# A two-expert feed-forward layer behind two graph layers: where the first matrices are held, and how the last stage's chunks are finished

## The chip, the core and the metric

The kernel runs on one core of one Trainium2 chip. Its engines work side by side, each through its own list of instructions in order: TensorE (PE in the profile, PEld its weight loads), VectorE (DVE), ScalarE (ACT), GpSimd (POOL) and SyncE (SP), whose list here only starts transfers. Semaphores order them against one another. The metric is the device time of one execution in microseconds (us), and what counts is the median over several executions.

## What is computed

The input is 3125 nodes of 256 features and 50,000 weighted edges. Four blocks each add their result to x: a graph attention layer, a feed-forward layer on half of the nodes, a graph sum with two 256 x 256 layers and batch norms, and the block that this change touches, a mixture of experts:

```python
xf  = layernorm(x)                                     # (3125, 256)
p   = softmax(rescaled softmax(mean(xf) @ Wr))         # 8 experts, one routing for all nodes
top_w, top_i = top_k(p, 2); top_w = softmax(top_w)
h   = gelu(xf @ W1[e] + b1[e])                         # W1[e]: 256 x 512, for the chosen two experts
y   = sum over the two of top_w * (h @ W2[e] + b2[e])  # W2[e]: 512 x 256
out = x + layernorm(y + xf) * gamma + beta
```

The routing is by the mean over all nodes, so all nodes go through the same two experts, and which two they are is known only when the kernel runs.

## The kernel before

The nodes lie in 25 tiles of 128 (NT); tile t of X is `X[:, t, :]`, 128 x 256 in float32, and the last tile holds 53 nodes. Five tiles make a chunk (TC = 5, NC = 5 chunks of CW = 640 nodes). The two chosen experts are treated as one layer of hidden width 1024: `w1s` holds their W1 side by side (128 x 2 x 1024), `w2s` their W2, `b1s` their biases, 8 columns of 128 (MH = 8).

**Routing.** After the second graph layer's results are added to X (L1744), VectorE takes each tile's statistics (L1193), and TensorE sums all nodes into the mean (L1133, 100 small matmuls). VectorE and ScalarE then work by turns through two softmaxes of 8 numbers and find the two largest (L1785, which writes `ri`, the experts' numbers). SP waits for `ri`, loads both numbers into registers (L472) and starts, one after the other, the transfers of W1 and b1 of the first expert, W1 and b1 of the second (L474, L477), and then of W2 and b2 (L480, L482). VectorE goes on to the softmax of the two weights (L1786), normalizes tiles 5 to 24 into XN (L1214; tiles 0 to 4 were done earlier), and then scales w2s by the weights (L1798) and sets Z = XN + the mixed b2 (L1799). TensorE spreads the two weights over the partitions (L1145), transposes chunk 0 (L870), and waits for all four transfers of W1 and b1 (L1154).

**The last stage.** For each chunk TensorE computes 16 groups of the hidden layer (L1162: one group is 128 hidden units by 320 nodes, two accumulating matmuls). ScalarE empties each group with a Gelu (L762) into `ht`; a group may begin when the Gelu of the group two before it is done. Then TensorE transposes the next chunk (L870) and makes the second product, five tiles of eight matmuls each (L1172); tile u waits until VectorE has taken tile u - 3 out of the same PSUM bank (`y_kept`, L1170). VectorE adds each tile to Z (L1805) and takes its statistics (L1193).

Finishing is done twice: once for chunks 0 to 3 together, and once for chunk 4. `finish` (L1812) turns the statistics into mean and variance, has ScalarE take a square root (`std`, L599: it loads ScalarE's Sqrt table first), takes the reciprocal (L1211), makes two passes over Z (L1229 with gamma, L1234 with beta) and adds the result into X (L1817). ScalarE's first square root stands in its list in the middle of chunk 4's Gelus (L758). SP stores chunks 0 to 3 with one transfer (L486) and chunk 4 with two: its four full tiles, and the 53 rows of the last tile (L488, L489).

Of the kernel before, what the change touches and what calls it, by code (L numbers as in the profile page):

```python
# [23 lines left out]
ALU = mybir.AluOpType  # L24
ACT = mybir.ActivationFunctionType
AX = mybir.AxisListType
ds = bass.ds

P = 128
N = 3125  # L30
# [46 lines left out]
MEANS = ((0, 3 * TC), (3 * TC, NT))  # L77
ROUNDS = 8
# [39 lines left out]
def build(nc, x, src, dst, edge_weight, g0_W, g0_as, g0_ad, g0_bias, g0_gamma, g0_beta, f0_wr, f0_br,  # L118
# [3 lines left out]
    with ctx:  # L122
# [15 lines left out]
        R1 = sb("R1", [P, NT * (MSG + HEADS)])  # L138
        R2 = sb("R2", [P, NT * MSG])
        R3 = sb("R3", [P, NT * MSG])  # L140
# [11 lines left out]
        b1s = sb("b1s", [P, MH])  # L152
        wext = sb("wext", [P, KD, MSG + HEADS])
# [122 lines left out]
        xts = [xt, R1[:, 0:KD * CW].rearrange("p (k c) -> p k c", k=KD)]  # L276
# [5 lines left out]
        pxt = [xt, xcf.rearrange("p (k c) -> p k c", k=KD)]  # L282
        same = [xcf[:, j * BATCH * P:(j + 1) * BATCH * P].rearrange("p (u e) -> p u e", u=BATCH) for j in range(2)]
# [50 lines left out]
        def posts_left():  # L334
# [15 lines left out]
            mcol_ready logit_done rexp_in rexp_out pair_ready pairw_ready wb_done expert_w1_in  # L350
# [44 lines left out]
        def _(sp):  # L395
# [74 lines left out]
            sp.dma_start(rows[:, BET, :], on_all(f1_beta)).then_inc(s["expert_b2_in"], 16)  # L470
            sp.wait_ge(s["pair_ready"], 2)
            chosen = [sp.value_load(ri[0:1, j:j + 1], min_val=0, max_val=EXPERTS - 1) for j in range(2)]  # L472
            for j, e in enumerate(chosen):
                sp.dma_start(w1s[:, :, j * FE:(j + 1) * FE],  # L474
                             f1_W1.rearrange("e (k p) f -> p (e k) f", p=P)[:, ds(e * KD, KD), :]).then_inc(s["expert_w1_in"], 16)
                with nc.allow_non_contiguous_dma(reason="a short vector, one feature on a partition"):
                    sp.dma_start(b1s[:, j * MH // 2:(j + 1) * MH // 2],  # L477
                                 f1_b1.rearrange("e (k p) -> p (e k)", p=P)[:, ds(e * (FE // P), FE // P)]).then_inc(s["expert_w1_in"], 16)
# [5 lines left out]
            sp.wait_ge(s["out_ready"], 1)  # L484
            early = (NC - 1) * TC
            sp.dma_start(nodes(out[0:early * P, :]), X[:, 0:early, :]).then_inc(s["stored"], 16)  # L486
            sp.wait_ge(s["out_ready"], 2)
            sp.dma_start(nodes(out[early * P:(NT - 1) * P, :]), X[:, early:NT - 1, :]).then_inc(s["stored"], 16)  # L488
            sp.dma_start(out[(NT - 1) * P:N, :], X[0:TAIL, NT - 1, :]).then_inc(s["stored"], 16)  # L489
            sp.wait_ge(s["stored"], 48)  # L490


# [1357 lines left out]
```

## Time and profile before

| | us |
|---|---|
| median of 3 executions | 1854.55 (1848.76 to 1858.76) |
| the profiled execution, its own time | 1853.04 |
| its span, first to last instruction | 1851.3 |

TensorE is busy for 1424.7 us of the span (77%), VectorE for 1050.1 (57%), ScalarE for 714.5 (39%), GpSimd for 1073.6 (58%). The graph layers, up to about 1612 us, are not touched by the change; routing and the last stage fill the rest, some 239 us. In views of the trace the times count from the start of the span. "L1162" is the line of the kernel that issued the instruction; a helper's line stands for all its callers. `out<-in` are the tiles written and read, "x64" is the number of instructions merged into one row, and in square brackets stands how long the engine was idle before them and who ended that. TensorE's float32 matmuls appear as two records each.

### The profile page before, as it was taken

What the parts mean: (1) busy time and instruction counts of PE and PEld (TensorE: products, weight loads), DVE (VectorE), ACT (ScalarE), POOL (GpSimd) and SP (SyncE); (2) the same over time, 40 slices, a digit from 0 to 9 for tenths busy, and PEclk for the clock granted to TensorE, in tenths of its full rate; (3) what the DMA queues carried; (4) which work ended last, traced back from release to release, by engine and by line L of the source; (5) the groups of instructions that cost most, each with busy time, mean ns of one, the idle gap of its engine ahead of it and who ended that gap; (6) DMA issues with size and microseconds to landing.
All of it is one profiled execution on the core that took longest, in us unless ns stands there. A gap on an engine that the chain in (4) does not pass through costs nothing.

```text
span 1851.3 us, 26913 instructions
## 1 busy us (share of the span) xinstructions
PE 1424.7 (77%) x6853; PEld 1175.8 (64%) x6853; DVE 1050.1 (57%) x4193; ACT 714.5 (39%) x2070; POOL 1073.6 (58%) x865
## 2 busy tenths in 40 slices
PE   2677888798887848987887878778666727779995
PEld 2566666677676636866666666667556625668874
DVE  6666787878888756555445445545544417640116
ACT  0345666576675731422422322332322214522231
POOL 1177777777777400788888888888888860000000
PEclk9878878877787869999999999899887867869998
DMA  4444444444444300566666666666666665010002
GB/s 150 152 121 120 128 120 123 119 122 130 120 122 119 91 0 1 66 71 70 72 72 71 70 71 72 71 72 72 71 71 71 71 101 178 0 52 1 1 0 70
DMA packets 122546, 151.48 MB, mean 82 GB/s; under 512 B 19197, under 2 KB 107139, under 8 KB 122404
## 3 DMA queue, kind: packets, MB, share of 16 engines
q0 software_dynamic: 80192, 111.01, 37.3%
q1 hardware_dynamic: 42212, 38.81, 6.6%
q8 instruction: 61, 1.00, 0.2%
q14 instruction: 81, 0.66, 0.1%
HBM read 76.58 MB, written 73.18 MB: 81 GB/s over the span
## 4 chain that ended last, share of the span: by engine, by line
issue 30%; PE 28%; DVE 16%; DMA 15%; POOL 4%; ACT 3%; DVEq 3%; SPq 1%; POOLq 0%; ACTq 0%
DMA sum<-R,rowid 10%; PE PS L993 8%; DVE R L1462 5%; PE PS L1162 4%; PE PS L1172 4%; POOL sum L586 3%; PE PS L1098 3%; DMA ht<-htab,gat 2%; DVE ht L1588 2%; PE PS L948 1%; PE PS L1133 1%; PE PS L1007 1%; PE PS L1086 1%; POOL ht L570 1%; PE PS L1019 1%
## 5 line engine op out<-in xcount | busy, mean ns | idle before, releaser
L586 POOL DMA_INDIRECT sum<-R,rowid x416 | 647.1, 1556 | 235.5 <-issue 108.0
L570 POOL DMA_INDIRECT ht<-htab,gat x416 | 412.8, 992 | 147.9 <-issue 107.0
L1086 PE MATMUL PS<-XN,R 128*128 x832 | 243.7, 444 | 174.7 <-ACT R L776 174.7
L993 PE MATMUL PS<-ht,R 128*128 128x260 f32 x832 | 284.8, 502 | 56.0 <-DVE ht L1588 55.4
L787 ACT ACTIVATE R<-PS 128x512 f32<-128x512 f32 x208 | 124.2, 597 | 520.4 <-DMA sum<-R,rowid 495.0
L1086 PEld LDWEIGHTS PS<-XN,R 128*128 128x128 f32 x832 | 172.8, 216 | 231.0 <-issue 204.8
L1616 DVE TENSOR_TENSOR xc<-PS,key 128x512 f32<-128x512 f32 x104 | 71.9, 692 | 353.8 <-PE PS L1037 353.8
L993 PEld LDWEIGHTS PS<-ht,R 128*128 128x128 f32 x832 | 198.4, 251 | 112.6 <-DVE ht L1588 74.2
L703 ACT ACTIVATE ht<-ht 128x64 f32<-128x64 f32 x832 | 209.9, 334 | 3.4
L1462 DVE TENSOR_TENSOR R<-PS,R 128x260 f32 x416 | 177.5, 427 | 29.0 <-PE PS L993 13.5
L948 PEld LDWEIGHTS PS<-qn,R 128*128 128x128 f32 x832 | 123.7, 219 | 17.0 <-issue 9.4
L1037 PEld LDWEIGHTS PS<-ident,key 128*128 128x128 f32 x832 | 127.9, 219 | 8.9 <-issue 0.4
L1037 PE MATMUL PS<-ident,key 128*128 128x128 f32 x832 | 125.9, 301 | 0.0
L1624 DVE TENSOR_SCALAR R<-iota,dloc,ewT 128x128 f32<-128x128 f32 x416 | 120.4, 395 | 0.0
L1619 DVE SCALAR_TENSOR_TENSOR R<-PS,key,lower 128x128 f32<-128x128 f32 x416 | 120.2, 345 | 0.0
L939 PE MATMUL PS<-ident,R 128*128 128x128 f32 x416 | 76.4, 313 | 54.2 <-DVE R L1450 53.0
L948 PE MATMUL PS<-qn,R 128*128 x832 | 115.9, 266 | 0.0
L1450 DVE TENSOR_SCALAR R<-iota,dloc 128x128 f32<-128x128 f32 x416 | 111.1, 295 | 8.4 <-DMA tiles<-ttab 8.4
L1070 PE MATMUL PS<-xc,R 128*128 128x128 f32 x832 | 114.0, 282 | 0.0
L1070 PEld LDWEIGHTS PS<-xc,R 128*128 128x128 f32 x832 | 106.5, 200 | 0.2
L698 ACT ACTIVATE ht<-ez 128x16 f32<-128x16 f32 x104 | 22.4, 215 | 203.9 <-DVE ez L1572 203.7
L1007 PE MATMUL PS<-R,w1s 128*128 128x320 f32 x320 | 96.6, 448 | 1.3 <-DVE X L1674 1.3
(302 smaller groups left out, 1978.2 us busy)
## 6 DMA issues: line engine op xcount, KB each, us to landing
sum<-zero SPq DMA_DIRECT2D x26, 384.0 KB
ht<-htab,gat POOLq DMA_INDIRECT x416
sum<-R,rowid POOLq DMA_INDIRECT x416, 3.8
R<-sum SPq DMA_DIRECT2D x9, 640.0 KB, 9.6
ht<-sum SPq DMA_DIRECT2D x6, 640.0 KB, 9.5
htab<-R SPq DMA_DIRECT2D x5, 650.0 KB, 7.0
X<-in_x_dram SPq DMA_DIRECT2D x1, 3072.0 KB
out_dram<-X SPq DMA_DIRECT2D x1, 2560.0 KB
```

The lines of the kernel that those rows point to most:

```text
L570: pool.indirect_dma_start(G[j][:, u, :], None, htab, bass.IndirectOffsetOnAxis(ap=gat[j][:, u:u + 1], axis=0)).then_inc(gathered[j], 16)
L586: pool.indirect_dma_start(sum1, bass.IndirectOffsetOnAxis(ap=rowid[b % RING][:, u:u + 1], axis=0), M[b % 2][:, u, :], None, compute_op=ALU ...
L703: last = act.activation(m, m, ACT.Copy, scale=G[j][:, u, D + h:D + h + 1])
L787: act.activation(M[h][:, u:u + 2, :], PS[:, 4 + u // 2, :].rearrange("p (u c) -> p u c", u=2), ACT.Copy).then_inc(s["sums_kept"], 1)
L948: mm = pe.matmul(PS[:, 2 + h, u * 2 * HEADS:(u + 1) * 2 * HEADS], node_edge[h][:, u, :], qn[:, ds(t[u], 1), :], start=True, stop=True)
L993: pe.matmul(PS[:, 4 + u, 0:MSG], edge_node[j][:, u, :], G[j][:, u, :], start=True, stop=True).then_inc(s["tile_summed"], 1)
L1037: mm = pe.matmul(PS[:, j % 2, u * P:(u + 1) * P], key[j][:, u:u + 1].to_broadcast([P, P]), ident[:, :], start=True, stop=True)
L1070: mm = pe.matmul(PS[:, 2 + h, u * P:(u + 1) * P], weight_node[h][:, u, :], same[h][:, u, :], start=True, stop=True)
L1086: mm = pe.matmul(sum_slot(u), node_src[h][:, u, :], XN[:, ds(t[u], 1), :], start=True, stop=True)
L1462: v.tensor_tensor(A[:, ds(t[u], 1), :], PS[:, 4 + u:5 + u, 0:MSG], A[:, ds(t[u], 1), :], ALU.add).then_inc(s["tile_added"], 1)
L1619: step(v.scalar_tensor_tensor(out=earlier[:, u, :], in0=PS[:, h, u * P:(u + 1) * P], scalar=key[j][:, u:u + 1], in1=lower[:, :], op0=ALU.i ...
L1624: mm = v.tensor_scalar(weight_node[h][:, u, :], iota[:, :], dloc[:, i:i + 1], ewT[:, i:i + 1], ALU.is_equal, ALU.mult)
```

## The change

All eight experts' W1 (4 MiB) and b1 are loaded into the chip before the routing is known: SP starts them as soon as the second graph layer's products are done, into `W1A`, which lies over R1 and the beginning of R2 (the three work areas become one tensor so that it can), and `b1a`. When `ri` is known, VectorE loads the two numbers into registers and copies each chosen expert's b1 and W1 from there to `b1s` and `w1s`, one expert before the softmax of the weights and one after it. TensorE waits for the first expert before group 0 and for the second before group 8; its small matmul that spreads the weights moves behind group 3 of chunk 0, and ScalarE's copy of the first transposed chunk stands ahead of the last routing Exp. The transposed chunks alternate between `xt` and `xc`, since R1 now holds W1A. SP starts only W2 and b2 after the routing.

In the last stage each of chunks 0 to 3 is finished by itself, its reciprocal root taken on VectorE (`slot_scales` and `slot_roots`, 18 small steps that stood in the kernel already). Chunk 4 is finished in three parts of 2, 2 and 1 tiles, with ScalarE's square root; the Sqrt table is loaded once, after the last Gelu. beta is added to X ahead (`add_beta`), so that a tile is finished by two instructions. Each part is stored by a transfer of its own, seven in all.

```diff
+OUTS = tuple((c * TC, (c + 1) * TC) for c in range(NC - 1)) + ((NT - 5, NT - 3), (NT - 3, NT - 1), (NT - 1, NT))
...
-        R1 = sb("R1", [P, NT * (MSG + HEADS)])
-        R2 = sb("R2", [P, NT * MSG])
-        R3 = sb("R3", [P, NT * MSG])
+        R = sb("R", [P, NT * (3 * MSG + HEADS)])
+        R1 = R[:, 0:NT * (MSG + HEADS)]
+        R2 = R[:, NT * (MSG + HEADS):NT * (2 * MSG + HEADS)]
+        R3 = R[:, NT * (2 * MSG + HEADS):NT * (3 * MSG + HEADS)]
+        W1A = R[:, 0:EXPERTS * KD * FE].rearrange("p (e f) -> p e f", f=FE)
...
+        b1a = sb("b1a", [P, EXPERTS * FE // P])
...
-        xts = [xt, R1[:, 0:KD * CW].rearrange("p (k c) -> p k c", k=KD)]
...
         pxt = [xt, xcf.rearrange("p (k c) -> p k c", k=KD)]
+        xts = pxt
...
             sp.dma_start(rows[:, BET, :], on_all(f1_beta)).then_inc(s["expert_b2_in"], 16)
+            sp.wait_ge(s["h2_done"], 4 * NC)
+            for k in range(KD):
+                sp.dma_start(W1A.rearrange("p (e k) f -> p e k f", k=KD)[:, :, k, :],
+                             f1_W1.rearrange("e (k p) f -> p e k f", p=P)[:, :, k, :]).then_inc(s["all_w1_in"], 16)
+            with nc.allow_non_contiguous_dma(reason="short vectors, one feature on a partition"):
+                sp.dma_start(b1a[:, :], f1_b1.rearrange("e (k p) -> p (e k)", p=P)).then_inc(s["all_w1_in"], 16)
             sp.wait_ge(s["pair_ready"], 2)
             chosen = [sp.value_load(ri[0:1, j:j + 1], min_val=0, max_val=EXPERTS - 1) for j in range(2)]
-            for j, e in enumerate(chosen):
-                sp.dma_start(w1s[:, :, j * FE:(j + 1) * FE],
-                             f1_W1.rearrange("e (k p) f -> p (e k) f", p=P)[:, ds(e * KD, KD), :]).then_inc(s["expert_w1_in"], 16)
-                with nc.allow_non_contiguous_dma(reason="a short vector, one feature on a partition"):
-                    sp.dma_start(b1s[:, j * MH // 2:(j + 1) * MH // 2],
-                                 f1_b1.rearrange("e (k p) -> p (e k)", p=P)[:, ds(e * (FE // P), FE // P)]).then_inc(s["expert_w1_in"], 16)
...
-            sp.wait_ge(s["out_ready"], 1)
-            early = (NC - 1) * TC
-            sp.dma_start(nodes(out[0:early * P, :]), X[:, 0:early, :]).then_inc(s["stored"], 16)
-            sp.wait_ge(s["out_ready"], 2)
-            sp.dma_start(nodes(out[early * P:(NT - 1) * P, :]), X[:, early:NT - 1, :]).then_inc(s["stored"], 16)
-            sp.dma_start(out[(NT - 1) * P:N, :], X[0:TAIL, NT - 1, :]).then_inc(s["stored"], 16)
-            sp.wait_ge(s["stored"], 48)
+            for n, (lo, hi) in enumerate(OUTS):
+                sp.wait_ge(s["out_ready"], n + 1)
+                if hi < NT:
+                    sp.dma_start(nodes(out[lo * P:hi * P, :]), X[:, lo:hi, :]).then_inc(s["stored"], 16)
+                else:
+                    sp.dma_start(out[lo * P:N, :], X[0:TAIL, lo, :]).then_inc(s["stored"], 16)
+            sp.wait_ge(s["stored"], 16 * len(OUTS))
...
-            def std(lo=0, hi=NT):
+            def std(lo=0, hi=NT, load=True):
...
-                act.preload_act_table(ACT.Sqrt)
+                if load:
+                    act.preload_act_table(ACT.Sqrt)
...
             def ffn():
                 act.preload_act_table(ACT.Gelu)
                 groups = 2 * MH
-                turned(0, "fx_read", "fx_ready", xts[0])
-                act.wait_ge(s["expert_w1_in"], 64)
                 for i in range(NC):
                     for g in range(groups):
-                        if g == groups // 2 and i == NC - 1:
-                            std(0, (NC - 1) * TC)
                         m, half = g // 2, g % 2
+                        if i == 0 and g % MH == 0:
+                            act.wait_ge(s["expert_w1_in"], g // MH + 1)
...
             act.activation(rt[:, 5, :], rt[:, 4, :], ACT.Exp, bias=r1[:, 1:2]).then_inc(s["rexp_out"], 1)
+            turned(0, "fx_read", "fx_ready", xts[0])
             act.wait_ge(s["rexp_in"], 3)
...
             ffn()
-            std((NC - 1) * TC, NT)
+            for n, (lo, hi) in enumerate(OUTS[NC - 1:]):
+                std(lo, hi, n == 0)
...
             mm.then_inc(s["logit_done"], 1)
-            pe.wait_ge(s["pairw_ready"], 1)
-            pe.matmul(PS[:, 6, 0:2], ones[0:1, :], rt[0:1, 9, 0:2], start=True, stop=True).then_inc(s["wb_done"], 1)
...
             turn_f(0)
-            pe.wait_ge(s["expert_w1_in"], 64)
             for i in range(NC):
                 pe.wait_ge(s["fx_ready"], i + 1)
                 for g in range(groups):
                     m, half = g // 2, g % 2
+                    if i == 0 and g % MH == 0:
+                        pe.wait_ge(s["expert_w1_in"], g // MH + 1)
+                    if i == 0 and g == MH // 2:
+                        pe.wait_ge(s["pairw_ready"], 1)
+                        pe.matmul(PS[:, 6, 0:2], ones[0:1, :], rt[0:1, 9, 0:2], start=True, stop=True).then_inc(s["wb_done"], 1)
...
             v.max_index(ri[:, :], rt[:, 7, :], rt[:, 6, :]).then_inc(s["pair_ready"], 1)
+            v.wait_ge(s["pair_ready"], 2)
+            v.wait_ge(s["all_w1_in"], 16 * 3)
+            e_regs = [v.alloc_register(f"dve_expert{j}") for j in range(2)]
+            v.load(e_regs, ri[0:1, 0:2])
+            chosen = [v.snap(r, min_val=0, max_val=EXPERTS - 1) for r in e_regs]
+
+            def take_expert(j):
+                link(v.tensor_copy(b1s[:, j * MH // 2:(j + 1) * MH // 2], b1a[:, ds(chosen[j] * (FE // P), FE // P)]))
+                v.tensor_copy(w1s[:, :, j * FE:(j + 1) * FE], W1A[:, ds(chosen[j] * KD, KD), :]).then_inc(s["expert_w1_in"], 1)
+
+            take_expert(0)
             softmax(3, 7, 8, 9, 2).then_inc(s["pairw_ready"], 1)
+            take_expert(1)
             apply(tile(X), tile(XN), TC, NT)
...
-            def add_y(i):
-                for u in range(TC):
...
+            def add_y(t):
+                u = t % TC
+                v.wait_ge(s["y_done"], t + 1)
+                v.tensor_tensor(Z[:, t:t + 1, :], PS[:, 5 + u % 3:6 + u % 3, 0:D], Z[:, t:t + 1, :],
+                                ALU.add).then_inc(s["y_kept"], 1)
+
+            def y_stats(t):
+                v.wait_ge(s["y_kept"], t + 1 + FREE)
+                v.bn_stats(st[:, t, :], Z[:, t, :]).then_inc(s["stat"], 1)
+
+            def add_beta(lo, hi):
+                x = X[:, lo:hi, :]
+                link(v.tensor_tensor(x, x, row(BET, hi - lo), ALU.add))
 
             def finish(lo, hi):
 
-                scales(lo, hi)
-                with v.Fori(lo // TC, hi // TC) as i:
-                    apply_affine(i, tile(Z))
-                v.tensor_tensor(X[:, lo:hi, :], Z[:, lo:hi, :], X[:, lo:hi, :], ALU.add).then_inc(s["out_ready"], 1)
-
-            with v.Fori(0, NC - 1) as i:
-                add_y(i)
-            finish(0, (NC - 1) * TC)
-            add_y(NC - 1)
-            finish((NC - 1) * TC, NT)
+                for t in range(lo, hi):
+                    link(v.scalar_tensor_tensor(out=Z[:, t, :], in0=Z[:, t, :], scalar=mean[:, t:t + 1], in1=rows[:, GAM, :],
+                                                op0=ALU.subtract, op1=ALU.mult))
+                    last = v.scalar_tensor_tensor(out=X[:, t, :], in0=Z[:, t, :], scalar=rstd[:, t:t + 1], in1=X[:, t, :],
+                                                  op0=ALU.mult, op1=ALU.add)
+                    if t < hi - 1:
+                        link(last)
+                last.then_inc(s["out_ready"], 1)
+
+            for n, (lo, hi) in enumerate(OUTS):
+                if n < NC:
+                    add_beta(n * TC, (n + 1) * TC)
+                for t in range(lo, hi):
+                    add_y(t)
+                    if n >= NC - 1:
+                        y_stats(t)
+                if n < NC - 1:
+                    for t in range(lo, hi):
+                        y_stats(t)
+                    stat_count[0] += hi - lo
+                    v.wait_ge(s["stat"], stat_count[0])
+                    slot_scales(lo, hi)
+                    slot_roots(lo, hi)
+                else:
+                    scales(lo, hi)
+                finish(lo, hi)
```

## Rows read from the trace of the kernel before

**Rows 1.** Chain that ended last, 1569 to 1852: start, length in us, what.

```profile
1569.53 24.27 PE PS L1098 x80
...
1642.96 4.92 DMA b1s<-in_L_ffn_b_dram
1647.93 20.00 PE PS L1162 x64
1667.93 1.09 PE PS L870 x10
1669.02 17.27 PE PS L1172 x80
1686.29 17.23 PE PS L1162 x64
```

**Rows 2.** Timeline of routing, 1635 to 1648: start, length, engine, line, operation.

```profile
1635.36 0.25 PE L1142 MATMUL PS<-wr,mcol 128*1 128x8 f32 x4 [0.58 <-DVE mcol L1761]
...
1638.31 0.30 ACT L851 ACTIVATE rt<-rt,r 1x8 f32<-1x8 f32 x1 [1.82 <-DVE r L1770]
...
1639.53 0.15 DVE L1785 FIND_INDEX8 ri<-rt 1x8 uint32<-1x8 f32 x1
...
1640.91 0.58 PE L1145 MATMUL PS<-rt,ones 1*128 1x2 f32 x2 [5.30 <-DVE rt L1774]
1640.99 6.55 DVE L1214 TENSOR_SCALAR XN<-X,mean,rstd  x20
...
1641.22 0.40 SPq L474 DMA_DIRECT2D w1s<-in_L_ffn_W_dram  x1
...
1641.42 2.40 PE L870 MATMUL PS<-ident,XN 128*128 128x128 f32 x10
...
1643.85 1.24 ACT L612 ACTIVATE xt<-PS 128x1280 f32<-128x1280 f32 x1 [2.31 <-PE PS L870]
```

**Rows 3.** Timeline of VectorE, 725 to 728.

```profile
726.60 0.48 DVE L1674 SCALAR_TENSOR_TENSOR X<-PS,wm,X 128x256 f32 x1 [0.63 <-DVE wm L1668]
```

**Rows 4.** Groups by line and shape, 1594 to 1852: busy us, mean ns of one.

```profile
L1229 DVE SCALAR_TENSOR_TENSOR R<-R,mean,rows 128x256 f32<-128x256 f32 x5 | 2.1, 478 | 0.1
...
L1798 DVE TENSOR_SCALAR w2s<-w2s,wexp 128x1024 f32<-128x1024 f32 x2 | 1.4, 752 | 0.0
```

**Rows 5.** Busy time by stretch; the last three columns: granted clock, DMA share, GB/s.

```profile
1527.00:1543.00 16.00, 8.38 (x32) 6.38 (x33) 12.29 (x9) 3.09 (x4) 0.00 (x0) 0.58 1.10 348
1600.00:1640.00 40.00, 30.31 (x153) 29.01 (x151) 23.27 (x74) 10.14 (x15) 0.00 (x0) 0.59 0.00 1
...
1648.00:1653.00 5.00, 5.00 (x10) 3.23 (x11) 1.14 (x3) 0.93 (x2) 0.00 (x0) 0.50 0.59 197
...
1848.50:1850.50 2.00, 0.00 (x0) 0.00 (x0) 0.00 (x0) 0.00 (x0) 0.00 (x0) 0.50 0.07 24
```

**Rows 6.** DMA view, 76.4 to 79, where 2,560 elements of 4 bytes are loaded.

```profile
DMA packets 2580, 0.03 MB, mean 13 GB/s; under 512 B 2558, under 2 KB 2580, under 8 KB 2580
```

**Rows 7.** Timeline of the last stage's end, 1760 to 1852.

```profile
1802.25 1.28 ACT L602 ACT_TABLE_LOAD   x1
...
1805.75 8.42 PE L1162 MATMUL PS<-xt,w1s 128*128 128x320 f32 x24 [1.93 <-ACT ht L762]
...
1814.78 10.63 PE L1172 MATMUL PS<-w2s,ht 128*128 128x256 f32 x48 [0.62 <-ACT ht L762]
...
1828.36 7.17 PE L1172 MATMUL PS<-w2s,ht 128*128 128x256 f32 x32 [2.95 <-DVE R L1805]
...
1835.91 1.72 DVE L1193 BATCH_NORM_STATS2 st<-R 128x6 f32<-128x256 f32 x5
...
1839.21 2.07 DVE L1229 SCALAR_TENSOR_TENSOR R<-R,mean,rows 128x256 f32<-128x256 f32 x5
...
1843.46 1.49 DVE L1817 TENSOR_TENSOR X<-R,X 128x1280 f32<-128x1280 f32 x1 [0.21 <-DVE R L1234]
...
1845.41 0.40 SPq L489 DMA_DIRECT2D out_dram<-X  x1
```

More of the change, by code:

```diff
@@ L349, in build @@
             rstd_ready drop_ready dropped_done bnv_ready bnstd_ready bn_ready back_done back_added mean_done
-            mcol_ready logit_done rexp_in rexp_out pair_ready pairw_ready wb_done expert_w1_in
+            mcol_ready logit_done rexp_in rexp_out pair_ready pairw_ready wb_done expert_w1_in all_w1_in
             expert_w2_in expert_b2_in w2_scaled out_ready stored held
@@ L1799, in _ @@
             link(v.tensor_tensor(Z, XN[:, :, :], row(B2R), ALU.add))
-            def add_y(i):
-                for u in range(TC):
-                    t = i * TC + u
-                    v.wait_ge(s["y_done"], t + 1)
-                    v.tensor_tensor(Z[:, ds(t, 1), :], PS[:, 5 + u % 3:6 + u % 3, 0:D], Z[:, ds(t, 1), :],
-                                    ALU.add).then_inc(s["y_kept"], 1)
-                for u in range(TC):
-                    t = i * TC + u
-                    v.wait_ge(s["y_kept"], t + (1 + FREE))
-                    stats(tile(Z), t)
```

## Prediction

> **What bounds the kernel now.** I read the chain that ended last first, because it says which engine sets the end in which stage. From 1647.93 us on it is TensorE almost without a break: chunk 0's first product takes 20.00 us, then a transpose of 1.09 and a second product of 17.27; from chunk 1 on the first product takes 17.23, so a chunk's period is 35.59 [rows 1]. Ahead of that stands a transfer, the second expert's b1, on which TensorE waited from its last transpose to 1647.93. So two things can be had: an earlier start of chunk 0, and whatever keeps TensorE, and after it the output, beyond four clean periods.
>
> The timeline of routing shows what the start hangs on. The experts' numbers are written at 1639.68 (1639.53 + 0.15), SP starts its first transfer only at 1641.22, and TensorE's first matmul follows 8.25 us after the numbers [rows 1, 2].
>
> The timeline of the end shows three more losses. In chunk 4 ScalarE stops its Gelus for two table loads and a root [rows 7]; TensorE waits 1.93 us for it, and some matmuls behind the pause run at half pace. From the start of the first product at 1793.05 (1686.29 and three periods) to that of the second at 1814.78 it takes 21.73 us, against 17.23 + 0.62 (the 0.62 is the wait for the last Gelu, which stays) [rows 1, 7]. Then the second product ends at 1835.53 instead of after 17.27 us, because VectorE, busy finishing chunks 0 to 3, hasn't emptied the PSUM bank: 20.75, of which 2.95 is one idle stretch [rows 7]. Last, 9.42 us pass from TensorE's end to the end of L1817 at 1844.95, and 6.35 more until the span's end, the stores [rows 7].
>
> **The start.** The four W1 and b1 transfers leave the path after the routing. In their place VectorE waits, loads two registers, copies b1 and copies W1.
> - Register load with address arithmetic: the first L1674 shows 0.63 us of idle VectorE behind an instruction it waited for, with one load of this kind in between [rows 3]. SP needed 1.54 for two separate loads and its first issue [rows 2]. One load instruction now fetches both numbers, but there are two addresses to work out: 0.9, nearer the VectorE row.
> - b1 copy, 128 x 4, and its wait: 0.2, as the smallest VectorE steps here take 0.15 plus the wait.
> - W1 copy, 128 x 1024 within SBUF: 0.75 like L1798, which has that shape and one source [rows 4]. If a copy through a register address went at the pace of L1817 (1280 columns in 1.49 us [rows 7]) it would be 1.2.
> - Signal to TensorE: 0.05.
>
> Sum 1.9 us: the start moves from 1647.93 to 1641.6, **-6.35** (bounds: 0.63 + 0.2 + 0.75 + 0.05 gives -6.6, 1.54 + 0.2 + 1.2 + 0.05 gives -5.3). This holds only if nothing else is late. The transposes no longer stand behind L1145 and can follow L1142 (1635.6): 2.40 us at the low clock, to 1638.1. ScalarE copies them after its second Exp (1638.6) in 1.24 us: 1639.9, before 1641.6 [rows 2]. Behind VectorE's wait stand the softmax of the weights (some 1.3 us), the second copy (0.95) and 20 normalizations (6.55 [rows 2]); they end near 1650.5, and W2's scaling and Z near 1660, while the second product can't begin before 1641.6 + 21.4 = 1663. The second expert is copied by 1644, and group 8 comes some 10 us after the start. Gelu's table load of 1.28 ends near 1643.5, before the first group does.
>
> The matmul that spreads the weights now stands in the run of matmuls: 0.51 us at the low clock from its start to the next one's [rows 2], about half behind group 3, where chunk 0 has its full clock: **+0.3** (0.1 to 0.5).
>
> Is W1A there in time? TensorE's second graph layer (L1098) ends at 1593.8 [rows 1]. 4.19 MB at the 348 GB/s of the sums' load take 12.05 us; with 0.8 until data flows, 1606.7 [rows 5]. The DMA engines otherwise stand still from 1600 to 1640 [rows 5]. Behind it comes b1a: 4,096 packets of 4 bytes. The fast bound is 2,558 such packets in 2.6 us, 1.0 ns each [rows 6]: 4.2 us. The slow bound takes the whole 4.92 us of the second b1 load, issue to landing with two W1 transfers around it, for its 512 packets: 9.6 ns, 39 us [rows 1]. So it lands between 1613 (with 2 us of completion) and 1646; VectorE asks at 1639.7. I take the fast one, because rows 6 show such packets alone; cost 0, hidden behind statistics and mean, but up to 6.4 at the slow bound.
>
> The Trainium skill speaks against this transfer: "DMA: Bandwidth & Descriptors" (Rules for kernel authors) says that a strided last dimension makes one descriptor per element, and its section on measured bandwidth puts a floor of about 10.5 ns on a packet. By that page 4,096 packets are an estimated 43 us, the landing is at 1650, VectorE is 10 us late and the time would come out near 1844.5. Rows 6 show ten times that pace with the engines side by side, so here I hold with the trace.
>
> **Chunk 4.** Its two table loads and the root in mid-product go, since chunks 0 to 3 take their roots on VectorE: 21.73 - 17.85 = **-3.88**. The work that held VectorE goes into the gaps of chunks 0 to 3, so the second product takes 17.27: 20.75 - 17.27 = **-3.48**. What VectorE does instead, per chunk: add_beta 1.5, five additions 2.1, five statistics 1.7, 18 small steps at 0.2 = 3.6, ten linked steps of 0.52 = 5.2 (0.48 [rows 4] and the wait); 14.1 in a period of 35.59. About 12 of it falls between one chunk's last tile and the next chunk's first, which are 22 us apart. So it costs TensorE nothing; uncovered it would be 10 us a chunk.
>
> **The tail.** Counted from the start of chunk 4's second product, VectorE can take its tiles at 3.8, 7.2, 10.7, 14.1 and 17.6 (the pace of 3.45 a tile). The part of tiles 22 and 23 is the one that matters: addition to 14.5 (0.38 from TensorE's end to the statistics in the last tile [rows 7]), statistics to 15.0 (0.41, 1.72 for five overlapped [rows 7]), scales with ScalarE's root 1.58 (end of the statistics at 1837.63 to 1839.21 [rows 7]) to 16.6, four linked steps of 0.52 to 18.7. Tile 24 waits for that: addition and statistics to 19.6, scales to 21.1, two steps to 22.2. TensorE ends at 17.27, so 4.93 us remain behind it, where it was 9.42 to the end of L1817: **-4.5** (the earlier parts end before they disturb it; 0.5 either way for the linked steps).
>
> The last store is 53 rows. In the profile its data ran alone at 24 GB/s for two microseconds [rows 5], and from its issue at 1845.41 to the end it took 5.9 us, part of it behind the store of 512 KB. That one is gone; tiles 22 and 23 left 3.5 us earlier. From the part's end: 0.8 until data flows, 2.1 of data, 0.5 to 1 for completion, some 0.4 at the span's end: 4.2, against 6.35: **-2.15** (from 3.4, if data flows sooner, to 6.35).
>
> **Sum.** -6.35 + 0.3 - 3.88 - 3.48 - 4.5 - 2.15 = -20.1. The profiled execution (1853.04, its span 1851.3) becomes 1833.0; it lies 1.5 below the median shown, so against 1854.55 I predict **1834.5**.
>
> **Rivals.**
> - *VectorE is held by the 4-byte packets.* Everything behind its wait shifts: TensorE's start one for one. By the slow bound 6.4 us late, 1841; by the page's floor 1844.5. For it: no row shows 4,096 of them. Against: rows 6. Chance 0.08.
> - *The clock doesn't follow.* The granted clock is 0.5, that is 1.2 GHz, from the mean's matmuls up to 1653 [rows 5], 5 us into chunk 0, and chunk 0 pays 20.00 - 17.23 = 2.8 for it. I assume again 5 us. Should it rise at 1653 as before although matmuls start at 1641.6, 6.3 us more at half pace lose 3.2: 1837.7. For it: transposes and first product now have a gap of 3.5 us between them, hardly shorter than before (4.1). Chance 0.09.
> - *Slower.* The same wait, if the packets cost over 13 ns: 53 us of packets bring the landing to 1659.7, 20 us after VectorE asks, and all is lost; at 20 ns (82 us) VectorE is 49 us late and it would be 1883. Nothing in the rows speaks for it but that this size isn't shown. Chance 0.03.
> - *The forecast*, with its bounds: 0.80.
>
> **How the numbers follow.** The forecast's own range is 1832 (start -0.3, store -0.8, tail -0.5, wait) to 1839 (start +1.05, wb +0.2, store +2.15, tail +0.5). The executions shown spread from 5.8 below to 4.2 above their median, so 1829 below. Above it takes in the clock and the slow bound of the packets with some spread: 1843. Outside are the worst packets and rare spreads, under 2 in 10. About 0.5%, 9.3 us here, is what a measurement of this kernel can tell from no change: faster means under 1845.3. Forecast, clock and most of the first rival: 0.90; the rest of that rival, 0.07 with an odd spread; slower 0.03.
>
> **What would show it.** Start: first L1162-type matmul near 1641.6 with VectorE's copy as releaser, copy of W1 near 0.75, all_w1_in never the last to come. Clock: first product of chunk 0 near 20.3. Chunk 4: no pause between the Gelus, products of 17.2 and 17.3. Tail: last tile's two steps end 5 us behind TensorE, last store's end 4.2 after. I am wrong if VectorE waits on the b1a transfer, if its register load takes several us, or if the last store isn't shorter.

## The result and the profile after

The changed kernel takes 1830.12 us (median of 4 executions, 1827.36 to 1835.3), the kernel before 1855.19 (4 executions): a ratio of 0.9886, interval 0.9866 to 0.9906. The forecast was 1834.5 with 1829 to 1843. The profiled execution took 1831.44 with a span of 1829.7, against 1853.04 and 1851.3 of before: 21.6 us less, where the sum said 20.1.

The experts' numbers (`ri`) are written anywhere from 1634.43 to 1642.25 us in the twelve profiles of this document; most of that spread lies in the graph layers, whose work the change leaves as it was. So stages are compared below from the moment when these numbers are written (the end of FIND_INDEX8) to the end of the span: 211.6 us before (1639.68 to 1851.3), 190.3 after.

Routing after, from the timeline (start, length, engine, line, operation, and in brackets how long the engine was idle and who ended it):

```profile
1594.64 1.00 SPq L477 DMA_DIRECT2D R<-in_L_ffn_W_dram  x2
1595.69 3.09 SPq L480 DMA_DIRECT2D b1a<-in_L_ffn_b_dram  x1
...
1635.25 2.40 PE L875 MATMUL PS<-ident,XN 128*128 128x128 f32 x10
...
1638.22 1.21 ACT L617 ACTIVATE xt<-PS 128x1280 f32<-128x1280 f32 x1
...
1639.24 0.15 DVE L1791 FIND_INDEX8 ri<-rt 1x8 uint32<-1x8 f32 x1
1640.15 0.17 DVE L1799 COPY b1s<-b1a 128x4 f32 x1 [0.76 <-DVE ri L1791]
1640.49 0.69 DVE L1800 COPY w1s<-R 128x1024 f32 x1 [0.17 <-DVE b1s L1799]
...
1641.33 5.93 PE L1168 MATMUL PS<-xt,w1s 128*128 128x320 f32 x16 [3.68 <-DVE w1s L1800]
```

Read against [rows 2]: TensorE's first product follows the numbers by 1.94 us (1639.39 to 1641.33) instead of 8.25, and its releaser is VectorE's copy of W1. The bracket of the b1 copy names the numbers and no transfer: the early loads were there. The view of the tile b1a gives its transfer 14.4 us from issue to landing, so it lands at 1610.1, 29 us before VectorE asks.

The clock, from the busy time by stretch (the last three columns are granted clock, DMA share and GB/s):

```profile
1639.00:1642.00 3.00, 0.67 (x2) 0.51 (x3) 1.61 (x9) 0.97 (x3) 0.00 (x0) 0.50 0.00 1
1642.00:1644.00 2.00, 2.00 (x5) 1.34 (x4) 1.80 (x7) 1.14 (x2) 0.00 (x0) 0.50 0.89 290
1644.00:1646.00 2.00, 2.00 (x8) 1.34 (x7) 2.00 (x7) 0.95 (x2) 0.00 (x0) 0.97 0.71 222
```

It is at 0.50, 1.2 GHz, until about 1644.1: 2.8 us into chunk 0, where it was 5 us before [rows 5]. The last stage's end after, from the timeline again:

```profile
1785.65 17.39 PE L1168 MATMUL PS<-xt,w1s 128*128 128x320 f32 x64
...
1791.17 0.48 DVE L1836 SCALAR_TENSOR_TENSOR R<-R,mean,rows 128x256 f32<-128x256 f32 x1
...
1796.27 1.48 DVE L1831 TENSOR_TENSOR X<-X,rows 128x1280 f32<-128x1280 f32 x1
...
1803.62 1.28 ACT L607 ACT_TABLE_LOAD   x1
1803.65 17.53 PE L1178 MATMUL PS<-w2s,ht 128*128 128x256 f32 x80 [0.62 <-ACT ht L765]
...
1822.05 0.42 DVE L1822 TENSOR_TENSOR R<-PS,R 128x256 f32<-128x256 f32 x1
...
1824.85 0.48 DVE L1838 SCALAR_TENSOR_TENSOR X<-R,rstd,X 128x256 f32<-128x256 f32 x1
1825.36 0.29 SPq L493 DMA_DIRECT2D out_dram<-X  x1
```

Against [rows 7]: chunk 4's two products are unbroken (64 and 80 records, one row each); only the wait of 0.62 for the last Gelu stays. VectorE's ten steps for chunk 3 begin at 1791.17, and with beta added for chunk 4 it is done by 1797.75, 10 us before chunk 4's first tile. From its last step at 1825.33 it is 4.37 us to the end. The stretches of that store show one row again as thin as in [rows 5]:

```profile
1827.00:1829.00 2.00, 0.00 (x0) 0.00 (x0) 0.00 (x0) 0.00 (x0) 0.00 (x0) 0.50 0.06 19
```

A DMA share of 0.06 is one engine of sixteen.

### The profile page after: what moved, and what is told of

Read it like the earlier page. It is cut to its first block, busy times and chain, and to the rows that moved or that the text cites. A ratio compares the mean times of both kernels' runs of the same rounds, so it can differ in the third digit from the quotient of the medians.

```text
span 1829.7 us, 26895 instructions
## 1 busy us (share of the span) xinstructions
PE 1423.5 (78%) x6853; PEld 1174.2 (64%) x6853; DVE 1072.0 (59%) x4279; ACT 711.2 (39%) x2069; POOL 1071.2 (59%) x865
## 4 chain that ended last, share of the span: by engine, by line
issue 31%; PE 30%; DVE 15%; DMA 12%; POOL 4%; ACT 3%; DVEq 3%; SPq 1%; POOLq 0%; ACTq 0%
DMA sum<-R,rowid 9%; PE PS L998 9%; DVE R L1468 5%; PE PS L1168 5%; PE PS L1178 5%; POOL sum L590 3%; PE PS L1103 3%; DVE ht L1594 2%; DMA ht<-htab,gat 2%; PE PS L1012 1%; PE PS L1138 1%; PE PS L1091 1%; PE PS L953 1%; DVEq L1468 1%; POOL ht L574 1%
## 5 line engine op out<-in xcount | busy, mean ns | idle before, releaser
L1091 PE MATMUL PS<-XN,R 128*128 x832 | 248.3, 450 | 171.3 <-ACT R L779 171.1
L1024 PE MATMUL PS<-w2s,ht 128*128 128x256 f32 x400 | 97.0, 386 | 0.0
## 6 DMA issues: line engine op xcount, KB each, us to landing
R<-in_L_ffn_W_dram SPq DMA_DIRECT2D x2, 2048.0 KB, 10.4
```

Of the source, the lines that this page charges most:

```text
L1091: mm = pe.matmul(sum_slot(u), node_src[h][:, u, :], XN[:, ds(t[u], 1), :], start=True, stop=True)
```

## The experiments

Each ratio is against executions of the kernel before taken on the same chip (medians 1851.82, 1851.94 and 1851.66 in the three batches).

**Half of the change: the early W1 alone.** Finishing and stores as before, all else as in the change.

```diff
-            for n, (lo, hi) in enumerate(OUTS):
-                if n < NC:
-                    add_beta(n * TC, (n + 1) * TC)
...
+            with v.Fori(0, NC - 1) as i:
+                add_y(i)
+            finish(0, (NC - 1) * TC)
+            add_y(NC - 1)
+            finish((NC - 1) * TC, NT)
```

> Only the first half of the change: all eight W1 loaded ahead and the chosen two copied by VectorE; the last stage is finished as before (chunks 0 to 3 together, chunk 4 in one part, two roots on ScalarE). Theory (the terms add up, each in its own place): the first product starts some 1.9 us after the experts' numbers instead of 8.25, the small matmul in the stream costs 0.3, the low clock at the start of chunk 0 is worth 0 to 1 us either way; the span falls by 6 to 7 us against the kernel before, ratio 0.9965 (0.996 to 0.997), and chunk 4 still takes 21.7 us to its second product and 20.75 for it. Rival (the early start is given back, and all of the gain is the finishing): no difference, ratio 1.000. Rival (half of the gain or more is the start): ratio below 0.994.

Measured 1848.02 us, ratio 0.9983 (0.9973 to 0.9993). From the numbers to the end it is 207.9, only 3.7 less than before and not the 6 to 7 expected, although the first product starts 1.93 us after the numbers and chunk 4 stands 6.1 us earlier (147.2 after the numbers, before 153.4). The timeline of this kernel, a row of its chain (the start of chunk 4) and its stretches show where it went:

```profile
1637.11 0.15 DVE L1792 FIND_INDEX8 ri<-rt 1x8 uint32<-1x8 f32 x1
...
1639.19 6.76 PE L1169 MATMUL PS<-xt,w1s 128*128 128x320 f32 x16 [3.68 <-DVE w1s L1801]
...
1797.20 6.73 PE L1169 MATMUL PS<-xt,w1s 128*128 128x320 f32 x24 [1.93 <-ACT ht L767]
...
1819.40 1.08 DVE L1824 TENSOR_TENSOR R<-PS,R 128x256 f32<-128x256 f32 x3
...
1819.87 9.48 PE L1179 MATMUL PS<-w2s,ht 128*128 128x256 f32 x32 [4.70 <-DVE R L1824]
```

```profile
1784.50 8.63 PE PS L1169 x32
```

```profile
1817.00:1820.00 3.00, 0.13 (x1) 0.13 (x1) 3.00 (x3) 0.00 (x0) 0.00 (x0) 0.63 0.00 0
1820.00:1823.00 3.00, 3.00 (x7) 2.40 (x8) 0.48 (x2) 0.00 (x0) 0.00 (x0) 0.50 0.86 288
1823.00:1826.00 3.00, 3.00 (x12) 2.53 (x11) 0.06 (x1) 0.00 (x0) 0.00 (x0) 0.74 1.04 348
```

The row of before to set beside the three additions at 1819.40:

```profile
1827.88 1.08 DVE L1805 TENSOR_TENSOR R<-PS,R 128x256 f32<-128x256 f32 x3
```

VectorE's finish of chunks 0 to 3 hangs on ScalarE's root in mid-chunk. It reaches chunk 4's tiles 34.9 us after the chunk's start, and 34.83 before (1793.05 to 1827.88), so it came earlier together with the chunk. In this execution the first product behind the root kept its clock (24 records in 6.73, before 8.42 [rows 7]), so TensorE came sooner to the same wait: 4.70 us instead of 2.95. Up to the end of that wait the early start is whole: the last 32 records begin 182.6 us after the numbers, before 188.7. Behind it the clock was at 0.50, and they took 9.48 instead of 7.17. What is missing is this low clock. By the times of all executions the early start alone is worth 3.1 us (1.3 to 5.0), also less than expected; whether the clock was low at that place in the other executions, and whether the longer pause made it so, isn't shown.

**The other half: the chunks alone.** W1 and b1 by transfers after the routing, as before; finishing and stores as in the change.

```diff
-            sp.wait_ge(s["h2_done"], 4 * NC)
...
+            for j, e in enumerate(chosen):
+                sp.dma_start(w1s[:, :, j * FE:(j + 1) * FE],
...
```

> Only the second half of the change: chunks finished one by one, the last in three parts, seven stores; W1 and b1 of the chosen experts still come by transfers after the routing. Theory: the first product starts 8.25 us after the experts' numbers as before, chunk 4 takes 17.85 us to its second product and 17.3 for it, VectorE's last step ends 4 to 5 us after TensorE, the store takes 4.3; together 14 us less than before, ratio 0.9925 (0.991 to 0.9935). Rival (the two halves need each other, since VectorE has less room ahead of chunk 0 without the early start): less than 10 us, ratio above 0.9945.

Measured 1838.94 us, ratio 0.9936 (0.9922 to 0.9950), just above the range that the theory gave. A row of its timeline, and rows of its chain:

```profile
1634.28 0.15 DVE L1786 FIND_INDEX8 ri<-rt 1x8 uint32<-1x8 f32 x1
```

```profile
1643.13 19.28 PE PS L1163 x64
...
1787.54 17.24 PE PS L1163 x64
...
1805.38 14.09 PE PS L1173 x64
```

From the numbers to the end 197.1, 14.5 less than before; the terms for chunk 4, tail and store add up to 14.0. Chunk 4's first product takes 17.84 us to the start of the second. The first product of chunk 0 starts 8.70 us after the numbers and takes 19.28 (before 8.25 and 20.00). The halves give 3.7 + 14.5 = 18.2, the whole 21.3. Of the 3.1 between them 2.4 is what chunk 4 lost in the run of the first half, and 0.45 the later start in the run of the second. So these profiles put the difference down to low clock and a later transfer; that one half needs the other for its worth isn't shown.

**Chunk 4 finished in one part.**

```diff
-OUTS = ... + ((NT - 5, NT - 3), (NT - 3, NT - 1), (NT - 1, NT))
+OUTS = ... + ((NT - 5, NT),)
...
-                    sp.dma_start(out[lo * P:N, :], X[0:TAIL, lo, :]).then_inc(s["stored"], 16)
+                    sp.dma_start(nodes(out[lo * P:(NT - 1) * P, :]), X[:, lo:NT - 1, :]).then_inc(s["stored"], 16)
+                    sp.dma_start(out[(NT - 1) * P:N, :], X[0:TAIL, NT - 1, :]).then_inc(s["stored"], 16)
```

> The changed kernel with its last chunk in one part of five tiles (its four full tiles and the 53 rows stored by two transfers as before); everything else is as changed. Theory (the parts take VectorE's work out of the end): behind the last tile's statistics stand scales of 1.6 us and ten steps of 0.52 instead of two, so VectorE ends 8 us after TensorE rather than 4.5, and the store of 512 KB with the 53 rows behind it takes 6.3 us rather than 4.4; 5.5 us longer than the changed kernel, ratio to the kernel before 0.9915. Rival (the parts' own costs, three times the scales with ScalarE's root, eat what they save; the gain was the removal of the old two passes): within 1.5 us of the changed kernel, ratio 0.989.

Measured 1839.82 us, ratio 0.9935 (0.9921 to 0.9948); 196.6 us from the numbers to the end, 6.3 more than the change in its first profile and 5.9 more than in its second (below). Rows of its chain, then of its timeline:

```profile
1641.39 0.16 DVE ri L1792
...
1643.47 6.78 PE PS L1169 x16
```

```profile
1806.65 17.53 PE L1179 MATMUL PS<-w2s,ht 128*128 128x256 f32 x80 [0.62 <-ACT ht L766]
...
1826.59 0.48 DVE L1837 SCALAR_TENSOR_TENSOR R<-R,mean,rows 128x256 f32<-128x256 f32 x1
...
1831.28 0.48 DVE L1839 SCALAR_TENSOR_TENSOR X<-R,rstd,X 128x256 f32<-128x256 f32 x1
1831.79 0.37 SPq L493 DMA_DIRECT2D out_dram<-X  x1
1832.20 0.40 SPq L494 DMA_DIRECT2D out_dram<-X  x1
```

Ten linked steps stand behind the statistics here, two in the change. The last step ends 25.1 us after the second product's start instead of 21.7, and then two stores take 6.3 us to the end (1831.76 to 1838.1), as before the change. From the second product's start to the end it is 31.45 us against 26.05: the parts are worth 5.4, where the theory said 5.5. The rest of the 6.3 and 5.9 is the clock at the start of chunk 0, whose first 16 records took 6.78 here and 5.93 and 6.31 in the two profiles of the change.

**The price of 4-byte packets: eleven more b1 loads.** Eleven copies of the b1 load go to unused space ahead of the real one.

```diff
+                for j in range(11):
+                    sp.dma_start(b1x[:, j, :], f1_b1.rearrange("e (k p) -> p (e k)", p=P)).then_inc(s["all_w1_in"], 16)
...
-            v.wait_ge(s["all_w1_in"], 16 * 3)
+            v.wait_ge(s["all_w1_in"], 16 * 14)
```

> The changed kernel with the transfer of all experts' b1 (4,096 packets of 4 bytes) made twelve times, eleven of them into unused space, VectorE waiting for all; the output is that of the changed kernel. In the changed kernel the one such transfer lands some 4.5 us behind W1, 29 us before VectorE asks. Theory (packets of 4 bytes cost 1.1 ns each with 16 engines at work, and VectorE's wait passes on one for one what is late): twelve need 54 us, land near 1660 in the profile, VectorE waits 20 us, the span is 1850 and the time about that of the kernel before, ratio 0.999 (0.996 to 1.003). Rival (transfers side by side share their fixed costs, so that twelve cost little more than one): ratio 0.989. Rival (10 ns a packet): over 450 us longer.

Measured 1830.19 us, ratio 0.9894 (0.9877 to 0.9910), the change's own time, so the first theory's landing near 1660 is wrong. Rows of its timeline:

```profile
1590.70 35.96 SPq L482 DMA_DIRECT2D R<-in_L_ffn_b_dram  x11
1626.70 2.56 SPq L483 DMA_DIRECT2D b1a<-in_L_ffn_b_dram  x1
1636.28 0.17 DVE L1802 COPY b1s<-b1a 128x4 f32 x1 [0.76 <-DVE ri L1794]
```

Eleven issues take 35.96 us; one of them, behind the transfers of W1, took 9.62, and the median is 2.55. The last transfer lands 6.5 us after its issue, at 1633.2: 2.3 us before the numbers are there. The packets are faster than the 1.0 ns of [rows 6]: between 1603 and 1631 the DMA view counts 44,534 at a DMA share of 0.88, 0.63 ns each over all engines, so 4,096 of them cost about 2.6 us in sequence. The rival's ratio came, but not for its reason: each transfer still costs its 2.6 us, and they end before VectorE asks.

**Nineteen more b1 loads.** The same edit with 19, so that the wait must come.

> As with twelve transfers of all experts' b1, now twenty, nineteen of them into unused space; the output is that of the changed kernel. With twelve the last landed 42.5 us after the first was issued, 2 us before VectorE asked, one each 3.27 us. Theory (VectorE's wait passes on one for one what lands late): twenty land some 69 us after the first issue, 25 us after VectorE asks; the first product starts 27 us after the experts' numbers instead of 1.9, and the time is 25 us above the changed kernel, ratio to the kernel before 1.002 (0.999 to 1.005). Rival (SP's list of issues is what costs: W2's and b2's transfers stand behind it, and Z and the second product wait for them rather than the first): the first product starts on time, and the loss shows at the second product, under 10 us, ratio below 0.994.

Measured 1850.30 us, ratio 0.9991 (0.9975 to 1.0007). Rows of its timeline:

```profile
1652.29 2.38 SPq L483 DMA_DIRECT2D b1a<-in_L_ffn_b_dram  x1
...
1659.27 0.17 DVE L1802 COPY b1s<-b1a 128x4 f32 x1 [19.16 <-DMA b1a<-in_L_ffn_b_dram]
...
1660.45 3.95 PE L1171 MATMUL PS<-xt,w1s 128*128 128x320 f32 x8 [22.08 <-DVE w1s L1803]
```

Now the bracket names the transfer. VectorE is 18.4 us late (19.16 less the usual 0.76), and the time from the numbers to the end is 208.9, 18.2 above the change's 190.7 below: the wait passes to the end one for one. So the slower rival had its mechanism right; with one load the wait is 29 us away. The theory's 25 us was too much, since it took 3.27 us for each transfer: the twenty issues take 59.3 us, one of 9.64 among them, and the median of the nineteen is 2.52.

**Roots on ScalarE.** Chunks 0 to 3 are still finished one by one, but ScalarE takes their roots, in mid-product of the chunk after.

```diff
+                        if g == groups // 2 and i:
+                            std((i - 1) * TC, i * TC)
...
-                    slot_scales(lo, hi)
-                    slot_roots(lo, hi)
-                else:
-                    scales(lo, hi)
+                scales(lo, hi)
```

> The changed kernel with the roots of chunks 0 to 3 taken on ScalarE again, each in the middle of the next chunk's Gelus (two table loads and a root, four times), and the reciprocal on VectorE; chunks are still finished one by one. Theory (the stop of the Gelus holds TensorE 1.9 us a time, and the low clock behind the pause takes up to 1.7 more): 7.7 to 15 us longer than the changed kernel, ratio to the kernel before 0.993 to 0.997. Rival (the two PSUM banks and the faster pace behind the pause absorb it, and VectorE's blocked list was the cost): within 3 us of the changed kernel, ratio 0.989 to 0.990.

Measured 1843.41 us, ratio 0.9949 (0.9924 to 0.9974). Rows of its chain, chunk 1 and chunk 2:

```profile
1682.25 8.63 PE PS L1170 x32
...
1691.45 1.28 ACT L607
1693.06 1.28 ACT L767
1694.36 0.54 ACT ht L767
1694.94 8.42 PE PS L1170 x24
...
1734.40 6.73 PE PS L1170 x24
```

Chunk 1's first product takes 21.11 us instead of 17.23, as chunk 4's did before: the pause, and 24 records at 8.42 with the clock at 0.50 for about 3.4 us behind it. In chunks 2, 3 and 4 the same pause is followed by 6.73 at full clock, 2.2 us lost in each. The four add up to 10.4; from the numbers to the end it is 201.1, 10.5 above the 190.7. The 18 small steps on VectorE are what spares this.

**The gap filled.** 15 idle transposes, whose results nobody reads, stand between chunk 0's transposes and its first product, in TensorE's gap.

```diff
+FILL = 15
...
             turn_f(0)
+            for j in range(FILL):
+                pe.transpose(PS[:, 5, 0:P], XN[:, j % TC, 0:P], ident[:, :])
```

> The changed kernel with 15 more transposes of tiles of chunk 0 into an unused bank, behind chunk 0's own: they fill the 3.7 us in which TensorE stands still before the first product, and nobody reads them. Theory (the low clock at the start of chunk 0 is the pause ahead of it): the first product runs at the full clock from its first matmul or soon after, 17.3 to 18 us with the small matmul in it instead of 19.4 to 20.2; 2 us shorter than the changed kernel, ratio to the kernel before 0.9880. Rival (the clock rises a fixed time after the first product begins, whatever the transposes do): the first product takes 19.4 to 20.2 us, ratio 0.989.

Measured 1832.72 us, ratio 0.9890 (0.9870 to 0.9910), which alone tells nothing from the change. A row of its timeline and one of its stretches:

```profile
1641.93 4.72 PE L1171 MATMUL PS<-xt,w1s 128*128 128x320 f32 x16 [1.31 <-DVE w1s L1803]
```

```profile
1641.00:1642.00 1.00, 0.07 (x1) 0.10 (x1) 0.88 (x3) 0.00 (x0) 0.00 (x0) 1.00 0.00 0
```

The clock is at full speed when the first product starts, and its first 16 records take 4.72 instead of 5.93. From the numbers to the end: 189.1. The theory has the gap lower the clock, and that isn't what the trace shows: in the change the clock is at 0.50 in the stretch from 1616 to 1635 already, well before the gap, and here it rises at about 1639.6, inside the idle transposes, and stays up over the 1.31 us of idle that are left. Whether the shorter gap alone would do it wasn't tried.

**The last store divided: 48 rows and 5.**

```diff
-                    sp.dma_start(out[lo * P:N, :], X[0:TAIL, lo, :]).then_inc(s["stored"], 16)
+                    sp.dma_start(out[lo * P:lo * P + 48, :], X[0:48, lo, :]).then_inc(s["stored"], 16)
+                    sp.dma_start(out[lo * P + 48:N, :], X[48:TAIL, lo, :]).then_inc(s["stored"], 16)
```

> The changed kernel with the last store, 53 rows, split into 48 and 5 rows. Theory (the 53 rows go one after the other through one DMA engine, at 20 to 24 GB/s for 2.1 to 2.8 us, while 48 rows are shared by all 16): the end comes 1 to 1.4 us earlier, counted from VectorE's last step: 3.0 to 3.4 us instead of 4.4. Rival (the fixed cost of a store, and a second issue, make up the 4.4): no difference or 0.4 us longer. By the times alone neither can be told.

Measured 1832.16 us, ratio 0.9887 (0.9864 to 0.9909), no difference by the medians. By the profile there is one: 2.0 us from the first of these two issues to the end (1828.36 to 1830.4), where the one store took 4.34 (1825.36 to 1829.7). From VectorE's last step it is 2.1 us, where the theory gave 3.0 to 3.4: by the DMA views the data took about 2.9 us in the one store and 0.5 in the two, more than the 1 to 1.4 us that it took off. A stretch of it:

```profile
1829.00:1829.60 0.60, 0.00 (x0) 0.00 (x0) 0.00 (x0) 0.00 (x0) 0.00 (x0) 0.60 0.31 87
```

The Trainium skill has the reason in "DMA: Bandwidth & Descriptors", section "Why a DMA increments its semaphore by 16 and not by 1": a transfer is spread over the largest number of engines up to 16 that divides its slowest dimension. By that page 53 rows go through one engine and 48 through sixteen. The trace agrees: a DMA share of 0.06 and 19 GB/s for the 53 rows, 0.31 and 87 GB/s for the divided ones, with 0.64, the work of ten engines, in the busiest tenth of a microsecond.

**The change again, and both finds together.** Run side by side.

> The changed kernel once more, as the measure for the run beside it: ratio 0.988 to 0.9895. From the experts' numbers to the end of the span 190.5 to 191.5 us; the first 16 records of chunk 0's first product anywhere from 5.9 us (as in its first profile) to 7.0 us (as in the run with the divided store), by when the clock rises.

> The changed kernel with both finds together: 15 idle transposes in TensorE's gap ahead of chunk 0, and the last store divided into 48 and 5 rows. If the two are independent, as they lie 180 us apart, the first 16 records of chunk 0 take 4.7 us and the time from the last store's first issue to the end is 2.0 us: from the experts' numbers to the end 186.8 us, about 4 us less than the changed kernel run beside it, ratio 0.9863. The rival, an earlier start that VectorE or the clock takes back at the end, as where the early first matrices stood alone: over 188.5 us, ratio 0.9875 or more.

The change: 1833.56 us (1830.26 to 1834.61, 6 executions), ratio 0.9906 (0.9889 to 0.9922), 190.7 from the numbers to the end (1641.53 to 1832.2), its first 16 records in 6.31 us. The two finds together: 1825.74 us (1824.63 to 1830.28, 5 executions), ratio 0.9874 (0.9855 to 0.9894), and 186.8 from the numbers to the end (1636.06 to 1822.9), as the first theory said. Rows of its timeline:

```profile
1638.00 4.72 PE L1172 MATMUL PS<-xt,w1s 128*128 128x320 f32 x16 [1.28 <-DVE w1s L1804]
...
1820.82 0.34 SPq L494 DMA_DIRECT2D out_dram<-X  x1
1821.20 0.36 SPq L495 DMA_DIRECT2D out_dram<-X  x1
```

The two effects are independent, and nothing takes them back: 190.7 - 186.8 = 3.9, of which 1.6 is the first product and 2.3 the store. Between the two profiles another 5.5 us lie ahead of the numbers (1641.53 and 1636.06), in layers that are the same in both; the rest of the 7.8 between the medians is put down to that, but only one execution of each was traced. By its median this is the fastest version of the study; its interval still overlaps that of the change.

## Why the prediction was right

Each step of the sum had its mechanism, and most had their size.

| step | forecast, us | measured, us |
|---|---|---|
| numbers to first product | 1.9 | 1.94 |
| matmul of the weights | +0.3 | +0.31 |
| chunk 0's first product, the matmul included | 20.3 | 19.36; 19.74 in the second profile, up to 20.43 in others |
| chunk 4's first product to the second's start | 17.85 | 17.84 |
| second product's start to VectorE's last step | 22.2 | 21.68 |
| last step to the end | 4.2 | 4.37 |

- *The start.* The register wait was 0.76, the b1 copy 0.17 with another 0.17 of wait behind it, W1's copy 0.69: the row of [rows 4] was the right one, and a copy through a register address cost no more. Transposes and ScalarE's copy were done at 1639.43, 1.9 us before they were needed.
- *The 4-byte packets.* This was the widest choice, 4.2 against 39 us for one transfer, and the likelier end was right: about 2.6 us each where transfers stand in sequence (0.63 ns a packet), and in the change the landing at 1610.1, three us ahead of the earliest forecast. The floor of about 10.5 ns that the prediction took from the Trainium skill ("DMA: Bandwidth & Descriptors", section "Bandwidth") was measured there with 64 packets issued from GpSimd; for these packets from SP's queue it does not hold. Had the slower rival's price been true, its consequence would have been too: with twenty transfers each microsecond of VectorE's wait came out at the end.
- *The clock.* The forecast carried the 5 us of low clock over to the new start. The principle held, and the rival in which the clock stays low until 1653 is refuted (full from 1644.1); the size varied from one execution to the next. The first 16 records took 5.93, 6.29, 6.31, 6.76, 6.78, 6.79 and 7.00 us in seven profiles with the same code up to there and the same gap of 3.7 us, and 4.72 with the gap filled. The forecast of 20.3 for this product lies inside what these seven make of it, 19.36 to 20.43, near the slow end; that the change's first profile had the fastest of them is luck, and it is 0.94 of the 1.2 us by which the span from the numbers to the end beats the sum.
- *Chunk 4.* Both halves of the explanation were tested alone: with roots on ScalarE 2.2 to 3.9 us come back in each chunk that has one, and without the finish by chunks the pause before the second product's last tiles stays (4.70 us in the run of the early W1 alone).
- *The tail.* Finishing in parts is worth 5.4 us by the run that undoes it. Against the kernel before, which also made two passes, the terms for tail and store promised 6.65 and brought 7.0: from the second product's start to VectorE's last step it was 30.17 and is 21.68, of which the pause was to give 3.48, and the store went from 6.35 to 4.37. The last tile ended 0.5 us earlier than forecast: its addition began 18.40 us after the second product's start instead of 18.7, and from there to the end of its two steps it took 3.28 instead of 3.5.
- *The store.* 4.37 against 4.2. The forecast took the one thin stream at 24 GB/s as given; it need not be.

The sum then closes: -20.1, less 0.94 for the clock and 0.52 for the tail, plus 0.04 and 0.17 for start and store, is -21.35, and from the numbers to the end it was -21.3. The median of 1830.12 is 4.4 below the forecast; 1.25 of that are these terms in the traced execution, the rest is within the spread of the stage ahead of the routing. The second batch of executions of the same kernel gave 1833.56, 0.9 below the forecast.

What the prediction did not allow for is that the clock behind a pause comes and goes, in chunk 4 as well as at the start. The start with the small matmul was booked at 6.05; alone it brought 3.7, because in that execution the last 32 records of chunk 4 ran at low clock behind a pause of 4.70 us. In the whole change that pause is gone, and the gain stays. This is read from a single profile of each half; that the early start alone gives less than 6 us is shown by eleven executions, that it always loses it in this place isn't.

## What to carry to other kernels

Before a gain at the start of a stage is booked, follow the second chain (here VectorE's finish, which reaches the last chunk's tiles 34.9 us after that chunk's start whatever the start was) and see whether it moves with the start; then look at the pauses behind it, since the clock may fall there and take a part of the gain. Where a choice is known only at run time, loading all alternatives early cost nothing here, because the transfer engines stood idle and the last load landed 29 us before it was needed; with nineteen loads more it cost 18 us. The later copy on chip is priced by the nearest copy of the same shape. Look at the last transfer by its DMA share: 0.06 means one engine works, and dividing the rows can bring it down by half.

## What the runs showed of the hardware

- 4-byte packets in the queue that SP feeds took 0.63 ns each over all engines, at a DMA share of 0.88, once W1 was in (eleven more b1 loads; the same 0.63 with nineteen). SP was held by each issue of 4,096 of them for 2.2 to 3.5 us, and for 9.6 by the one in each of the two runs that stood behind W1; issues and packets move at about one pace, and which of them sets it was not tried.
- A pause of TensorE of the same 1.9 us is followed by full clock in three chunks and by about 3.4 us at 0.50 in one, within one execution (24 records in 6.73 or 8.42 us). A pause of 2.95 us was followed by full clock and one of 4.70 by low clock, in one execution each.
- 2.56 us of idle transposes between TensorE's last small matmuls and a product brought the full clock forward to the product's start; with both finds together 2.61 us of them did the same.
- Dividing a store of 53 rows into 48 and 5 took the time from VectorE's last step to the end from 4.37 to 2.1 us, although there is one issue more; the data itself took about 0.5 us instead of 2.9.
